# Rebuilt row pipeline at the end of a two-layer graph kernel: later finishing, the self part in the degree division, more banks, twelve held squares

## The diff under test

`HELD` leaves the last twelve second reads of column 14 for the tail, where eight were before; four fewer stand beside the last steps. The degree division becomes four VectorE operations per row that divide and add the self part at once; GpSimd's addition and its semaphore are gone. z is held for all 16 rows in place of two, as are the buffers behind it (they lie in tiles that are free by then). The banks for z go from two to four, those for the last squares from two to three, and TensorE runs `linear` one row later. GpSimd takes the root of row g-2 ahead of the norm of row g. `GROUPS` holds each row by itself. The store loop of the queue, the loops that only rename rows to groups, and small helpers are left out below.

```diff
+HELD = 12
+GROUPS = [(i,) for i in range(NB)]
...
         count = c + 1
         for i in range(count):
             s = NB * (c + 1) + RELEASE + (i * NB + NB - 1) // count
-            (beside[s] if s < STEPS else rest).append((i, c))
+            (beside[s] if s < STEPS and (c < NB - 2 or i < count - HELD) else rest).append((i, c))
     return beside, rest + [(i, NB - 1) for i in range(NB)]
...
-        relu_sum = sb("relu_sums", [P, 2, 2, T])
-        degree = sb("degree", [P, 2, T])
-        unit = sb("unit_scale", [P, 4, T])
-        rstd = sb("row_spread", [P, 2, 2, T])
-        def tail_rows(first, rows):
-            return h[:, first * T:(first + rows) * T, :].rearrange("p (b t) d -> p b t d", b=rows)
-        zz, relu, yc = tail_rows(0, 2), tail_rows(2, 2), tail_rows(4, 4)
-        relu_sq, ysq = h[:, 8 * T:9 * T, :], h[:, 9 * T:10 * T, :]
+        relu_sum = sb("relu_sums", [P, 2, NT])
+        degree = sb("degree", [P, NT])
+        unit = x_in[:, 0, 0:2 * NT].rearrange("p (k t) -> p k t", k=2)
+        rstd = x_in[:, 0, 2 * NT:4 * NT].rearrange("p (k t) -> p k t", k=2)
+        z_rows = h
+        y_rows = kst[:, :].bitcast(F32).rearrange("p (t d) -> p t d", d=D)
+        relu_sq = sup_t[:, :].rearrange("p (t d) -> p t d", d=D)
+        y_sq = q2[:, :, :].rearrange("p b i -> p (b i)").bitcast(F32).rearrange("p (t d) -> p t d", d=D)
...
-        again_bank = [acc_again, sc[0]]
-        z_bank = [sc[1], sc[2]]
+        again_bank = [acc_again, sc[0], sc[3]]
+        z_bank = [sc[1], sc[2], acc_sup, acc_nb]
         def again_acc(n):
-            return acc_again if n < FIRST_TAIL else again_bank[(n - FIRST_TAIL) % 2]
+            return acc_again if n < FIRST_TAIL else again_bank[(n - FIRST_TAIL) % 3]
         def added_before(n):
-            return n if n <= FIRST_TAIL else n - 1
+            return n if n <= FIRST_TAIL else max(FIRST_TAIL, n - 2)
         def z_of(i):
-            return z_bank[i % 2][:, 0:T * (D + 1)].rearrange("p (t d) -> p t d", d=D + 1)
+            return z_bank[i % 4][:, 0:T * (D + 1)].rearrange("p (t d) -> p t d", d=D + 1)
         block = ctx.enter_context(nc.Block())
...
                 pe.wait_ge(m["again_added"], LAST_ADD[i] + 1)
                 if i == NB - 1:
                     pe.wait_ge(m["self_added"], NB)
-                if i >= 2:
-                    pe.wait_ge(m["zz_ready"], i - 1)
+                if i == 3:
+                    pe.wait_ge(m["nb_saved"], NB - 1)
+                if i >= 4:
+                    pe.wait_ge(m["zz_ready"], i - 3)
                 for t in range(T):
                     mm = pe.matmul(z_of(i)[:, t, :], nb_t[:, i, t * P:(t + 1) * P], w_lin[:, 2 * D:3 * D + 1],
                                    start=True, stop=True)
...
             turn_x1(NB - 1)
             again(last)
             self_linear(NB - 1)
-            for i in range(1, NB):
+            again(last + 1)
+            for i in range(2, NB):
                 again(last + i)
-                linear(i - 1)
+                linear(i - 2)
+            linear(NB - 2)
             linear(NB - 1)
         @block.scalar
...
                 act.activation(self_lin(i), misc[:, 0:T * D].rearrange("p (t d) -> p t d", d=D), ACT.Copy)\
                     .then_inc(m["u_saved"], 1)
-            def rectify(i):
-                b = i % 2
-                act.wait_ge(m["zu_ready"], i + 1)
-                if i >= 2:
-                    act.wait_ge(m["y_ready"], i - 1)
-                for t in range(T):
-                    act.activation(relu[:, b, t, :], zz[:, b, t, :], ACT.Relu,
-                                   accum_out=relu_sum[:, b, 0, t:t + 1]).then_inc(m["r_part"], 1)
-                for t in range(T):
-                    act.wait_ge(m["r_part"], i * T + t + 1)
-                    mm = act.activation(relu_sq[:, t, :], relu[:, b, t, :], ACT.Square,
-                                        accum_out=relu_sum[:, b, 1, t:t + 1])
+            def rectify(g):
+                for i in GROUPS[g]:
+                    act.wait_ge(m["zz_ready"], i + 1)
+                    for t in range(i * T, (i + 1) * T):
+                        act.activation(z_rows[:, t, :], z_rows[:, t, :], ACT.Relu,
+                                       accum_out=relu_sum[:, 0, t:t + 1]).then_inc(m["r_part"], 1)
+                if g >= 1:
+                    act.wait_ge(m["r_ready"], g)
+                for i in GROUPS[g]:
+                    for t in range(i * T, (i + 1) * T):
+                        act.wait_ge(m["r_part"], t + 1)
+                        mm = act.activation(relu_sq[:, t % (2 * T), :], z_rows[:, t, :], ACT.Square,
+                                            accum_out=relu_sum[:, 1, t:t + 1])
                 mm.then_inc(m["r_ready"], 1)
-            def centre(i):
-                b = i % 2
-                act.wait_ge(m["rn_ready"], i + 1)
-                if i >= 4:
-                    act.wait_ge(m["out_ready"], i - 3)
-                for t in range(T):
-                    mm = act.activation(yc[:, i % 4, t, :], relu[:, b, t, :], ACT.Identity,
-                                        bias=unit[:, 2 * b + 1, t:t + 1], scale=unit[:, 2 * b, t:t + 1])
+            def centre(g):
+                act.wait_ge(m["rn_ready"], g + 1)
+                for i in GROUPS[g]:
+                    for t in range(i * T, (i + 1) * T):
+                        mm = act.activation(y_rows[:, t, :], z_rows[:, t, :], ACT.Identity,
+                                            bias=unit[:, 1, t:t + 1], scale=unit[:, 0, t:t + 1])
                 mm.then_inc(m["y_ready"], 1)
             for s in range(STEPS):
...
                 dve.tensor_copy(q2[D:P, i % 2, :], q1[0:D, o]).then_inc(m["q2_ready"], 1)
             def scale_linear(i):
-                b = i % 2
                 dve.wait_ge(m["z_ready"], i + 1)
-                if i >= 2:
-                    dve.wait_ge(m["r_ready"], i - 1)
-                then(dve.tensor_scalar(degree[:, b, :], z_of(i)[:, :, D], 1.0, None, ALU.max))
-                then(dve.reciprocal(degree[:, b, :], degree[:, b, :]))
-                dve.tensor_tensor(zz[:, b, :, :], z_of(i)[:, :, 0:D], spread(degree[:, b, :]), ALU.mult)\
-                    .then_inc(m["zz_ready"], 1)
-            def spread_of(i):
-                b = i % 2
-                dve.wait_ge(m["y_ready"], i + 1)
-                then(dve.tensor_tensor(yc[:, i % 4, :, :], yc[:, i % 4, :, :], x1_of(i), ALU.add))
-                then(dve.tensor_tensor(ysq[:, :, :], yc[:, i % 4, :, :], yc[:, i % 4, :, :], ALU.mult))
-                then(dve.tensor_reduce(rstd[:, b, 0, :], ysq[:, :, :], AX.X, ALU.add))
-                dve.tensor_scalar(rstd[:, b, 0, :], rstd[:, b, 0, :], 1.0 / D, EPS, ALU.mult, ALU.add)\
+                if i == NB - 1:
+                    dve.wait_ge(m["u_saved"], NB)
+                own = slice(i * T, (i + 1) * T)
+                then(dve.tensor_scalar(degree[:, own], z_of(i)[:, :, D], 1.0, None, ALU.max))
+                then(dve.reciprocal(degree[:, own], degree[:, own]))
+                for t in range(T):
+                    ins = dve.scalar_tensor_tensor(out=z_rows[:, i * T + t, :], in0=z_of(i)[:, t, 0:D],
+                                                   scalar=degree[:, i * T + t:i * T + t + 1],
+                                                   in1=self_lin(i)[:, t, :], op0=ALU.mult, op1=ALU.add)
+                ins.then_inc(m["zz_ready"], 1)
+            def spread_of(g):
+                dve.wait_ge(m["y_ready"], g + 1)
+                y, sq = y_rows[:, tiles(g), :], y_sq[:, 0:len(GROUPS[g]) * T, :]
+                then(dve.tensor_tensor(y, y, x1_group(g), ALU.add))
+                then(dve.tensor_tensor(sq, y, y, ALU.mult))
+                then(dve.tensor_reduce(rstd[:, 0, tiles(g)], sq, AX.X, ALU.add))
+                dve.tensor_scalar(rstd[:, 0, tiles(g)], rstd[:, 0, tiles(g)], 1.0 / D, EPS, ALU.mult, ALU.add)\
                     .then_inc(m["ve_ready"], 1)
-            def finish(i):
-                b = i % 2
-                dve.wait_ge(m["rstd_ready"], i + 1)
-                dve.tensor_tensor(y_out(i).rearrange("p (t d) -> p t d", d=D), yc[:, i % 4, :, :], spread(rstd[:, b, 1, :]), ALU.mult)\
+            def finish(g):
+                dve.wait_ge(m["rstd_ready"], g + 1)
+                dve.tensor_tensor(out_tiles(g), y_rows[:, tiles(g), :], over(rstd[:, 1, :], g), ALU.mult)\
                     .then_inc(m["out_ready"], 1)
             for s in range(STEPS):
...
                 add_again(n)
             add_again(last)
             add_self(NB - 1)
-            for i in range(1, NB + 4):
-                if i < NB:
-                    add_again(last + i)
-                if 1 <= i <= NB:
-                    scale_linear(i - 1)
-                if 3 <= i < NB + 3:
-                    spread_of(i - 3)
-                if i >= 4:
-                    finish(i - 4)
+            for g in range(len(GROUPS) + 4):
+                if g < len(GROUPS):
```

(101 more changed lines are left out.)

## What the kernel has to compute

```python
# N = 8192, D = 64
att = adj * sigmoid((2 + 2 * (qm @ k.T)) / att_scale + att_bias)   # layer 0
support = att @ h
x1 = layernorm(x + support / sqrt(abs(inner(support))))
deg = maximum(adj.sum(1) + 1, 1)                                   # layer 1
z = concat([x1, (adj @ x1 + x1) / deg]) @ W + b
out = relu(z)
out = out / maximum(norm(out), 1e-12)
x2 = layernorm(x1 + out)
```

## Where the time went without the edit

| what | value |
|---|---|
| median of three runs | 1552.65 us (1552.53 to 1552.83) |
| the profiled execution, its own time | 1552.81 us |
| its span | 1551.0 us |
| TensorE busy | 1474.4 us (95%) |
| VectorE busy | 881.6 us (57%) |
| ScalarE busy | 849.9 us (55%) |
| GpSimd busy | 304.2 us (20%) |

### Profiler output for the unedited kernel

One profiled execution on the slowest core, in us unless ns is written; L12 is line 12 of the kernel. 1 busy time (PEld: TensorE's weight loads), 2 busy tenths in 40 slices (PEclk: granted clock), 3 DMA queues, 4 the chain that ended last, 5 costly groups with the idle time before them and its releaser, 6 DMA issues.

```text
span 1551.0 us, 23668 instructions
## 1 busy us (share of the span) xinstructions
PE 1474.4 (95%) x9056; PEld 641.6 (41%) x9056; DVE 881.6 (57%) x1520; ACT 849.9 (55%) x1530; POOL 304.2 (20%) x673
## 2 busy tenths in 40 slices
PE   6969999999999999999999999999999999999773
PEld 5944444444443434343434333343433333333331
DVE  3757777666575646564655545455454544453355
ACT  3667777767675656554645444454444444442354
POOL 3520303203030303030302002030020300301456
PEclk9869999999999999999999999999999999999865
DMA  9018788778696968786868677777777777778800
GB/s 317 22 42 306 266 302 316 277 277 334 232 372 244 337 230 341 264 338 256 343 248 341 260 295 309 272 298 297 313 284 299 287 285 301 299 296 330 326 21 31
DMA packets 61769, 419.14 MB, mean 270 GB/s; under 512 B 7062, under 2 KB 11351, under 8 KB 11416
## 3 DMA queue, kind: packets, MB, share of 16 engines
q1 hardware_dynamic: 61656, 417.64, 70.6%
HBM read 415.52 MB, written 2.10 MB: 269 GB/s over the span
## 4 chain that ended last, share of the span: by engine, by line
issue 75%; POOLq 16%; POOL 2%; PE 1%; DVE 0%
POOLq L794 15%; POOL row_spread L859 1%; POOLq L838 1%; PE bank L550 0%; POOL row_scalars L850 0%; POOLq L854 0%; POOL row_scalars L820 0%; POOL h L845 0%; POOLq L79 0%; PE bank L573 0%; PE bank L567 0%; PE bank L584 0%; POOL w_folded L864 0%; DVE h L746 0%; DVE product L761 0%
## 5 line engine op out<-in xcount | busy, mean ns | idle before, releaser
L674 ACT ACTIVATE bank<-bank,score_constants 128x512 f32<-128x512 f32 x1024 | 705.8, 749 | 555.8 <-PE bank L515 555.6
L711 DVE TENSOR_TENSOR product<-bank,adjacency_ring 128x512 f32<-128x512 f32 x1024 | 664.8, 689 | 281.6 <-ACT bank L674 280.6
L525 PE MATMUL bank<-product,h 128*64 128x512 f32 x2048 | 482.0, 592 | 0.0
L512 PE MATMUL bank<-q_stack,k_stack 128*64 128x512 f16 x2048 | 393.2, 381 | 2.8 <-PEq L178 2.6
L515 PE MATMUL bank<-q_row_swapped,k_stack 128*64 128x512 f16 x2048 | 392.4, 380 | 0.0
L550 PE MATMUL bank<-adjacency_ring,one_and_x 128*64 128x512 f32 x1088 | 269.7, 621 | 0.0
L721 DVE TENSOR_TENSOR neighbour_t<-bank,neighbour_t 128x512 f32<-128x512 f32 x136 | 94.0, 691 | 301.7 <-PE bank L550 301.7
L537 PE MATMUL bank<-adjacency_ring,one_and_x 128*64 128x512 f32 x960 | 225.9, 592 | 0.0
L525 PEld LDWEIGHTS bank<-product,h 128*64 128x64 f32 x2048 | 143.7, 137 | 193.8 <-issue 148.5
L816 POOL TENSOR_TENSOR work_a<-support_nat 128x256 f32<-128x256 f32 x16 | 9.8, 612 | 1059.7 <-ACT support_nat L633 1059.7
L512 PEld LDWEIGHTS bank<-q_stack,k_stack 128*64 128x64 f16 x2048 | 116.3, 110 | 146.4 <-issue 63.8
(11 more groups left out here) (119 smaller groups left out, 681.6 us busy)
## 6 DMA issues: line engine op xcount, KB each, us to landing
adjacency_ring<-adj_sq SPq DMA_DIRECT2D x392, 1024.0 KB, 6.8
x_of_row<-x_nat SPq DMA_DIRECT2D x16, 128.0 KB, 4.3
x<-product SPq DMA_DIRECT2D x16, 128.0 KB, 1.7
neighbour_t<-x_t SPq DMA_DIRECT2D x1, 1820.0 KB
neighbour_t<-x_t SPq DMA_DIRECT2D x1, 260.0 KB
w_rows_sb<-w_rows SPq DMA_DIRECT2D x1, 193.0 KB, 13.2
wqk_sb<-wqk_t SPq DMA_DIRECT2D x1, 32.5 KB
w_sb<-w_t SPq DMA_DIRECT2D x1, 16.2 KB
```

What stands on the lines that cost most here:

```text
L512: pe.matmul(sc[t][o:o + D, :], kst[:, c + o:c + o + D], q1[:, i * S:(i + 1) * S], start=True, stop=False)
L525: mm = pe.matmul(acc_sup[o:o + D, :], h[:, j * T + t, :], prod[s % 2][:, t, :], start=k == 0 and t < 2, stop=k == NB - 1 and t >= 2)
L674: act.activation(sc[t][:, :], sc[t][:, :], ACT.Sigmoid, bias=cst[:, 6:7], scale=cst[:, 5:6]).then_inc(att_ready[t], 1)
L711: dve.tensor_tensor(prod[s % 2][:, t, :], sc[t][:, :], ring[:, slot(n), t, :], ALU.mult)\
```

## Expected

The prediction took the second-layer rows to be bound by a ring of waits, with no engine full. 1552.65 less 7 us for the opening and 24 us for twelve rows gave about 1522 us, range 1513 to 1535.

## Timing with the edit

The kernel now needs 2.6% less time.

The changed kernel takes 1511.70 us (median of four runs, 1510.80 to 1512.50) beside 1552.59 us of the kernel before; the ratio is 0.9737 (95% interval 0.9720 to 0.9754). The profiled execution took 1512.50 us, its span is 1510.7 us, 40.3 us less than before.

What follows compares the result with a forecast made beforehand.

Steps and rivals of the forecast that it cites:

- a ring of waits that opens: Second-layer rows: ScalarE waits for GpSimd's addition, that for VectorE, that for GpSimd's root; opens to about engine needs, 3.4 to 3.7 us.
- The gain of the rows: Twelve second-layer rows at the kernel's end go from 6.17 to 4.2 us each, 24 us gained.
- the new row period of 4.2 us: Time per second-layer row after the change: engine needs of 3.4 to 3.7 us plus hand-offs, with TensorE's clock at 0.65.
- The opening: Last first-layer row: four squares fill TensorE's 5.82 us idle time, the next square gets back up to 1.9 us; 7 us gained.
- one more row of slack: Second-layer rows: VectorE's finishing gets one more row of slack, helping open the ring; no separate size given.
- later finishing: VectorE's finishing in the second-layer rows, said with the separate VectorE operations to make a possible new ring of 6.8 us per row.
- The way to slower: Second-layer rows: separate VectorE operations and later finishing make a new ring, costing 8 us, 1556 us; chance of slower 0.02.
- near half clock: Second-layer rows: if TensorE stays there, rows take about 5.6 us and the time is near 1538 us; no chance given.

## Looking back

### Why the prediction had the ring right and missed the size

The forecast was 1522 us, 1513 to 1535; the kernel takes 1511.70 us, below the range. The direction was right, and so was the mechanism in the main: a ring of waits that opens. The gain of the rows was sized a quarter too small, 24 us in place of 31.4.

**Main cause: a ring of waits between VectorE and GpSimd, made by the order of GpSimd's list.** In the kernel before, GpSimd added the self part of row i, then computed the norm of row i-1, then the root of row i-3. The timeline of VectorE and GpSimd in the kernel before shows one turn:

```profile
1521.35 0.17 DVE L755 TENSOR_SCALAR row_spread<-row_spread 128x4 f32<-128x4 f32 x1
...
1524.09 0.42 DVE L761 TENSOR_TENSOR product<-h,row_spread 128x256 f32<-128x256 f32 x1 [2.57 <-POOL row_spread L859]
1524.43 0.68 DVE L721 TENSOR_TENSOR neighbour_t<-bank,neighbour_t 128x512 f32<-128x512 f32 x1
...
1525.43 0.42 DVE L746 TENSOR_TENSOR h<-bank,degree 128x256 f32<-128x256 f32 x1
...
1525.93 0.83 POOL L845 TENSOR_TENSOR h<-h,q_stack 128x256 f32<-128x256 f32 x1 [1.88 <-DVE h L746]
...
1527.28 1.04 POOL L851 TENSOR_TENSOR unit_scale<-row_scalars,minus_half 128x4 f32<-128x4 f32 x1
...
1529.21 1.03 POOL L859 TENSOR_TENSOR row_spread<-row_spread,minus_half 128x4 f32<-128x4 f32 x1 [0.16 <-issue]
1530.28 0.42 DVE L761 TENSOR_TENSOR product<-h,row_spread 128x256 f32<-128x256 f32 x1 [2.57 <-POOL row_spread L859]
```

From one finishing (L761) to GpSimd's addition (L845) it is 1.84 us on VectorE, from there to the next finishing 4.35 us on GpSimd: 6.19 us, though neither engine is full. The input of the root at 1529.21 was written in the turn before, by 1521.52 (L755), and lay ready for 7.7 us; only its place in the list held it back. Shown by single moves: the root put first, and nothing else, took the kernel before from 1550.48 to 1529.36 us; the self part moved to VectorE, and nothing else, took it from 1550.44 to 1522.23; both, to 1518.50; and the changed kernel with GpSimd's old list put back took 1543.60 us at 6.08 us per row. So either move opens the ring, and both together give 31.9 of the 40.9 us. Most of the rest is the four more held squares: with eight in the changed kernel the time is 7.9 us longer.

**The step that failed: the new row period of 4.2 us.** The forecast saw that the engines need 3.4 to 3.7 us per row, and TensorE 2.91 us at full clock; it then took 4.2 us, because TensorE's clock had been 0.65 in the slow rows. The rows take 3.55 us, what VectorE's operations add up to from start to start (it is busy for 3.34 us of it). Twelve rows gained 31.4 us, not 24. The clock of 0.65 was an effect of the ring: TensorE stood idle there for 0.6 to 3.2 us in every row that still had a square. With GpSimd's old list put back in the changed kernel the clock was 0.68 again. With the root put first alone TensorE stopped 1.30 us in a row, its squares took 1.94 us as at full clock, and the mean was 0.93. In the changed kernel it stops 0.58 us per row, the granted clock is 1.00 (2.4 GHz) over the first eight rows, and TensorE is not the limit. Only where it had no more squares to do, and waited 2.45 us for VectorE, did the next weight multiplication take 1.97 us instead of 1.11:

```profile
1487.38 1.11 PE L607 MATMUL bank<-w_folded,neighbour_t 128*128 128x65 f32 x8 [0.58 <-DVE neighbour_t L745]
1490.93 1.97 PE L607 MATMUL bank<-w_folded,neighbour_t 128*128 128x65 f32 x8 [2.45 <-DVE neighbour_t L745]
```

So the clock of the stalled rows did not carry over to the same work without the stall. The nearer rows for it were the three opening rows of the kernel before, which run at 2.91 us each and 1.00, though without any stop. The Trainium skill, page "TensorE: Matmul & The Clock Gate", Part 1, says that the lower clock is the default and that activity lifts it; the trace agrees (0.65 in the rows with the long stops, 1.00 in those with stops of 0.58 us).

The forecast also put TensorE at 3.75 us per row in the slow rows, by dividing the busy time of their window by twelve. That window holds nine squares, 29.27 us, and eleven weight multiplications, 16.31 us: a full row took TensorE about 4.7 us there. The conclusion that it was not full at 6.17 us per row stands; but 4.2 us is neither this nor the 2.91 us at full clock, and no row shows it.

**The opening was sized rightly, in part by luck.** Four squares moved into TensorE's idle time were counted at 7 us. The first division came 6.9 us earlier, and with eight held squares in the changed kernel the first weight multiplication came 7.7 us later than with twelve. The 6.9 carries about 2 us of scatter: with the root put first alone, and the opening as before, the first division came at 1450.12 in place of 1452.52. And one term was missing: as the weights are applied a row later, one more square, about 1.8 us, stands ahead of the first weight multiplication. What made up for it: the turn came 5.7 us earlier, and with the clock kept up the turn, the square behind it and the multiplication after that took 2.8 us less.

**Not counted: filling and draining.** From the first division to the first finished row it took 12.27 us instead of 15.55, because the ring had already caught the first rows: with GpSimd's old list put back in the changed kernel it was 15.49 us again. The last three rows and the store took 1.3 us more; why, no run shows. Together 2 us. With the 7.4 us of the rows that is nearly all of the 10 us between forecast and result.

**Two reasons given were wrong.** The forecast said that the ring would open also because each row gets its own buffers and VectorE's finishing one more row of slack. VectorE's list has the same distance between division and finishing in both kernels; what comes earlier is GpSimd's root, so the "later finishing" of the title names no delay on VectorE. And the kernel before with only the addition moved to VectorE and the root put first, with two-place buffers and the old banks, runs its rows at 3.55 us like the changed kernel with all its places.

**The way to slower did not come.** The fear was a new ring of 6.8 us per row and 1556 us. Its sum was off as well: 1552.65 less 7 us for the opening and with 12 x 0.63 = 7.6 us for the rows added is about 1553 us. What is left when the root stands behind the norm is a ring over ScalarE of 3.91 us; the new order opens that too. Nor did TensorE stay near half clock, with rows of 5.6 us and 1538 us: its clock was 1.00 in the first eight rows.

### What to carry to other kernels

When several engines each work through a list in order and none is full, follow one turn of the timeline from a wait to its releaser until you come back to the same line; if the piece that is waited for had its input long before, its place in the list is the price, and moving two lines can do what more buffers cannot. When such a ring opens, size the new period by the fullest engine's operations taken with their starts, and take TensorE's clock from a stretch where it is as busy as it will be, not from the stalled rows.

### What had not been expected of the hardware

VectorE's squaring of a row (128 x 256, both inputs in SBUF) took 0.83 us in the kernel before, where it started during GpSimd's addition of the same size, and 0.42 to 0.43 us in the changed kernel and also in the kernel before with the root put first, where it ran beside GpSimd's small operations; with GpSimd's old list in the changed kernel it was 0.83 us again. The first fence is of the kernel before, the second of the same kernel with the root put first:

```profile
1525.77 0.41 DVE L752 TENSOR_TENSOR h<-h,one_and_x 128x256 f32<-128x256 f32 x1
1525.93 0.83 POOL L845 TENSOR_TENSOR h<-h,q_stack 128x256 f32<-128x256 f32 x1 [1.88 <-DVE h L746]
1526.22 0.83 DVE L753 TENSOR_TENSOR h<-h 128x256 f32<-128x256 f32 x1
```

```profile
1495.75 0.72 POOL L845 TENSOR_TENSOR h<-h,q_stack 128x256 f32<-128x256 f32 x1
1496.08 0.68 DVE L752 TENSOR_TENSOR h<-h,one_and_x 128x256 f32<-128x256 f32 x1 [0.81 <-ACT h L667]
1496.79 0.43 DVE L753 TENSOR_TENSOR h<-h 128x256 f32<-128x256 f32 x1
```

In each pair the one that starts second is the one that takes longer. The addition of x1 (L752) takes 0.41 us where it begins 0.16 us ahead of GpSimd's addition, and 0.68 us where it begins 0.33 us behind it. GpSimd's addition takes 0.83 us in the first case and 0.72 us in the second. Both lengthened VectorE operations end 0.29 us after GpSimd's addition. The Trainium skill, "GPSIMD Engine Reference", section 1, states that GpSimd shares its SBUF interfaces with VectorE, with contention for VectorE operations with two SBUF inputs; the trace agrees for these two (0.83 us against 0.43, 0.68 against 0.41). The removed addition of the kernel before thus gave VectorE back 0.4 us per row, about what its division with the self part costs more: 0.78 us from start to next start (four operations), against 0.34.
